# Second half of the q/k stack loads moved from slot 0 to slot 1 of a batch

### Which function is being tuned?

```python
x = x + attn(layernorm(x))     # attn ends in LN(proj + resid) * gamma + beta
x = x + ffn(layernorm(x))
# attn: scores = (q @ k.T) / sqrt(8), causal; softmax; @ v; @ w_proj + b_proj
# ffn:  probs = softmax(t @ Wr + br); gate = the top 2 of 16
#       out = sum_e gate_e * (relu(t @ W1_e + b1_e) @ W2_e + b2_e)
```

### Which lines change?

STB goes from place 4 of slot 0 to place 2 of slot 1. In SLOT, place `x` 4 stands behind `S` 8 and place `x` 2 behind `M`, so SyncE's order in a step becomes: row of maxima of slot 0, k parts out, first half, row of maxima of slot 1, second half, row of maxima of slot 2. No other engine's program has STB in it.

```diff
 EXTRA = {
     (0, 2): [("W12", 0), ("STA", 1)],
     (0, 3): [("XB0", -1), ("R", -2)],
-    (0, 4): [("STB", 1)],
     (0, 5): [("XB1", -1), ("TOP", -2)],
     (0, 6): [("A", -1), ("W13", 0)],
     (1, 0): [("PROJ", -1)],
-    (1, 2): [("C", -2), ("SCATTER0", -2), ("COPY", -2)],
+    (1, 2): [("STB", 1), ("C", -2), ("SCATTER0", -2), ("COPY", -2)],
```

### What does the profiler show before the change?

How to read it: one execution, slowest core, us unless ns; L and a number is a source line. 1 busy time by engine, 2 the same in 40 slices (tenths; PEclk the granted TensorE clock), 3 DMA queues, 4 the chain that set the end, 5 groups by cost and what they waited for, 6 DMA issues and landing times.

```text
span 686.8 us, 17040 instructions
## 1 busy us (share of the span) xinstructions
PE 527.7 (77%) x4293; PEld 345.8 (50%) x4326; DVE 447.8 (65%) x1402; ACT 379.9 (55%) x915; POOL 365.5 (53%) x577
## 2 busy tenths in 40 slices
PE   2168599799898897998895997722299999999940
PEld 0034255345354354454452453321199999999930
DVE  4267476668669668778675676154267777777726
ACT  4326477686685775876673677511055555555520
POOL 7113244554884875875875575754334454544444
PEclk9999899999999999999998899855589999999975
DMA  3425235145145244253286130533412222222228
GB/s 75 110 89 133 72 86 131 35 124 139 39 122 148 61 118 119 63 133 99 79 223 170 41 86 18 185 138 107 102 46 67 60 59 67 60 58 66 58 86 281
DMA packets 61937, 67.79 MB, mean 99 GB/s; under 512 B 8402, under 2 KB 52245, under 8 KB 59456
## 3 DMA queue, kind: packets, MB, share of 16 engines
q1 hardware_dynamic: 56128, 58.22, 31.1%
q0 software_dynamic: 4608, 8.47, 3.9%
q10 hardware_dynamic: 1152, 0.53, 0.4%
HBM read 44.63 MB, written 21.12 MB: 96 GB/s over the span
## 4 chain that ended last, share of the span: by engine, by line
PE 39%; DMA 19%; issue 13%; DVE 12%; POOL 8%; ACT 5%; SPq 1%; DVEq 1%; POOLq 1%; ACTq 0%
DMA result_rows<-yg,ydest 8%; PE pO L844 8%; PE pU L874 7%; DMA qs<-nmT 7%; PE pS L860 6%; PE pU L992 4%; PE pS L1002 4%; PE pU L878 3%; PE pM L832 2%; POOL pr L596 2%; POOL routed_rows L643 2%; PE pM L922 2%; ACT yg L790 1%; ACT z L686 1%; PE pM L947 1%
## 5 line engine op out<-in xcount | busy, mean ns | idle before, releaser
L700 ACT ACTIVATE pr<-pS 128x512 f32<-128x512 f32 (+1 forms) x352 | 188.9, 559 | 100.3 <-PE pS L860 73.4
L874 PE MATMUL pU<-ks,qs 96*128 96x512 bf16 (+3 forms) x512 | 120.2, 316 | 22.7 <-DMA ks<-k_parts 17.8
L656 POOL DMA_INDIRECT result_rows<-yg,ydest x80 | 78.8, 985 | 95.9 <-ACT yg L790 80.8
L844 PE MATMUL pO<-pr,va 128*9 128x512 f32 (+3 forms) x1024 | 96.9, 452 | 37.9 <-DMA qs<-nmT 22.5
L1063 DVE TENSOR_REDUCE nmax<-pU 128x2 f32<-128x1024 f32 x64 | 78.4, 1225 | 71.9 <-PE pU L878 70.4
L596 POOL TENSOR_SCALAR_AFFINE_SELECT pr<-pr 128x512 f32<-128x512 f32 x128 | 81.1, 638 | 64.6 <-ACT pr L700 61.3
L860 PE MATMUL pS<-qs,ks 128*128 128x256 bf16 (+3 forms) x480 | 109.3, 301 | 7.2 <-ACT pr L700 6.4
L643 POOL DMA_INDIRECT routed_rows<-rows,dest x64 | 65.5, 1024 | 55.8 <-DVE res_row L1181 36.0
L1002 PE MATMUL pS<-qs,xnT 128*128 x640 | 87.3, 280 | 0.3 <-issue 0.2
L874 PEld LDWEIGHTS pU<-ks,qs 96*128 96x128 bf16 x512 | 46.7, 101 | 80.8 <-issue 32.4
L860 PEld LDWEIGHTS pS<-qs,ks 128*128 128x128 bf16 x512 | 45.9, 99 | 76.0 <-ACT pr L700 33.1
(11 more groups left out here) (168 smaller groups left out, 852.1 us busy)
## 6 DMA issues: line engine op xcount, KB each, us to landing
ks<-k_parts SPq DMA_DIRECT2D x48, 192.0 KB
qs<-q_parts SPq DMA_DIRECT2D x16, 384.0 KB
xg<-routed_rows SPq DMA_DIRECT2D x80, 65.0 KB, 1.8
w1s<-L_ffn_W SPq DMA_DIRECT2D x4, 1024.0 KB, 6.9
ks<-result_rows SPq DMA_DIRECT2D x8, 512.0 KB, 7.0
q_parts<-parts SPq DMA_DIRECT2D x16, 192.0 KB, 2.8
k_parts<-parts SPq DMA_DIRECT2D x16, 192.0 KB, 2.7
qs<-q_parts SPq DMA_DIRECT2D x16, 192.0 KB
```

The source lines that it names most:

```text
L656: pool.indirect_dma_start(results[:, :], bass.IndirectOffsetOnAxis(ap=ydest[q][:, 0:1], axis=0), yg[q % 2][:, :], None, bounds_check=2 * B ...
L700: act.activation(prob_of[kb][:, h:h + nh, :], pS[:, (g + i) % 2, 0:nh * QN[kb]].rearrange("p (h q) -> p h q", h=nh), ACT.Exp, scale=SCALE) ...
L844: last = pe.matmul(pO[32 * h:32 * h + HD + 1, kb * P:T], va[pvp][:, kb, G * gm + h, :], prob_of[kb][:, h, :], start=(kb == 0), stop=(kb == ...
L874: pe.matmul(dst, qs[0:MROW, p1, h, qt * P:(qt + 1) * P], ks[0:MROW, p1, h, 0:(qt + 1) * P], start=start, stop=False, skip_group_check=True)
```

### How long did it take before?

| what | value |
|---|---|
| median of 3 runs | 686.7 us (685.23 to 689.4) |
| the profiled execution, own time | 688.54 us |
| its span | 686.8 us |
| granted TensorE clock, mean | 0.915 |
| busy, share of span: PE / DVE / ACT / POOL | 77% / 65% / 55% / 53% |
| queue q1 (hardware), share of 16 engines | 31.1% |
| chain that ended last, by engine | PE 39%, DMA 19%, issue 13%, DVE 12%, POOL 8%, ACT 5% |
| of it `qs<-nmT` (row of maxima) | 7% |

### What was expected?

The prediction took TensorE to set the pace, stopped once a batch by the q/k queue. From 686.7 us it took 22 of stops and added 4 of returning waits, 668.7; it predicted 668.5 us, range 661 to 679.

### Faster or slower?

New time over old: 0.9748, so faster.

Four runs of each side on one chip: median 688.03 us before (685.23 to 689.4; the 686.7 us above is the median of the first three), 670.31 us after (666.09 to 673.24). The ratio is 0.9748, 95% interval 0.9710 to 0.9786: faster by 2.5%, and 17.7 us between the medians.

A forecast was written before the change was run, and what follows sets the result against it.

The forecast's parts named there:

- the sum: Whole kernel: 22 us of stops go, 4 us return as other waits, 686.7 - 22 + 4 = 668.7 us.
- The stop and what holds the row: Start of slot 2: TensorE idles for slot 1's 12 KB row while stacks ahead drain; about 23.4 us in all.
- The row's new landing, and the next row: Slot 1's row in by about 217 or 218, before TensorE asks at 220.3; second half in by about 226.
- two stops a batch and 700 us: Slot 2's row held up by the second half, 2 us more at each of seven; slower by over 1%: 0.04.
- The remainder with the weights: Batch with expert weights: half the stacks goes, two megabytes stay, so 1.5 us of its 8.10 us stop stands.
- That TensorE sets the pace: Around the change TensorE sets the pace, standing still once in each batch for the q/k queue.
- what returns as other waits: Some of the 22 us returns as waits on ScalarE, GpSimd and the router chain, 4 us by estimate.
- The stop's price: Stops at slot 2's start counted by their length: about 23.4 us in all, of which 22 us go.

### Why the time came out as forecast, and where the sum was wrong

**Main cause.** The kernel is faster by 17.7 us (medians 688.03 and 670.31, ratio 0.9748) because in three of the seven batches that load stacks, batches 0, 1 and 6, the 12 KB row of maxima no longer waits behind the second half of the stack loads, 1,152 KB, so that TensorE does not stop, or in batch 6 stops for less, at the start of slot 2. With the new order in those three batches alone the kernel took 671.89 us, with it in the other four alone 691.39.

**The stop and what holds the row: right.** The forecast said that TensorE stands still once a batch for the row, and that the wait is the drain of the loads ahead of it. With one part of the second half moved behind the row (576 KB) and the other left ahead, the row of the first batch landed 7.1 or 7.8 us after its issue instead of 10.7; with no loads under way the same row was through within 1.9 us. What the forecast called the queue is better called the backlog of the transfer engines: with the row issued by ScalarE into a queue of its own the kernel took 687.79 us, ratio 0.9997, and the row landed 11.3 us after its issue in batch 0 and 11.6 in batch 6, against 10.7 and 13.0.

**The row's new landing, and the next row: right.** The forecast had the row back before TensorE asks for it, and the second half in close to slot 2's row, which has most of a slot to spare. After the change no batch stops for slot 1's row but the one with expert weights, and none for slot 2's: in batch 3 that row was issued at 213.48 us, and from 214 to 216 us the queue moved nothing but 51 packets of 0.01 MB together. The way in which the time would have been worse, two stops a batch and 700 us, did not happen.

**The remainder with the weights: somewhat small.** The forecast left 1.5 us of the 8.1 us stop standing; 2.9 were left. Two other kernels with the new order in that batch, with the old order kept in batches 2 to 5 or with one scatter moved, had 1.6 and 2.3 left. That it is the weights, which still stand ahead of the row, was not tested.

**That TensorE sets the pace: wrong in batches 2 to 5.** The forecast took TensorE to set the pace around the change and put 4 us by estimate for what returns as other waits. In batches 2 to 5 all 8.1 us of stops (1.59, 2.40, 2.69 and 1.46) came back: these batches took 196.99 us before and 197.32 after. There GpSimd needs 13.2 us from its first scatter of slot 1 to the selection that TensorE needs in slot 2, with the stop or without it. With one scatter taken out of that run of work it was 11.5 us, and the time from slot 2's copy to slot 3's fell to 12.7 us from 14.4 to 16.0; but the slot that received the scatter grew by 1.3 to 1.4 us, and the kernel took 672.25 us, no faster.

**The stop's price: a term was missing.** In batches 0, 1 and 6 each stop was worth more than its length: 19.4 us gained against 6.3 + 2.9 + 4.8 = 14.1 us of stop (4.8 is 7.73 less the 2.93 left, on the weight loads). The excess is the clock, which the forecast left out: from slot 2's first eight products to the next copy TensorE took 4.79, 5.15 and 6.14 us at a mean granted clock of 0.72, 0.67 and 0.55, and after the change the same 31 products took 3.56, 3.55 and 3.55 us at 1.00. That is 5.4 us. At 0.50, which is 1.2 GHz, the same eight products took 1.47 us instead of 0.83. The page "TensorE: Matmul & The Clock Gate" of the Trainium skill, section "Part 1: The HAM clock gate", tells of the same two levels.

So the stops that went were worth 22.2 us, as the sum had it (22), but 8.1 came back where the sum had 4, and the clock gave 5.4 where it had nothing. That is 19.5 us, against 19.35 measured up to the last copy in the two profiled executions; the medians, 17.7 us apart, are nearer to the forecast's 18. The forecast of 668.5 us is near the measured 670.31 because these two errors nearly cancel, and that is luck.

### What carries over to other kernels?

A small transfer that an engine waits for is held by the loads issued just ahead of it, and in this kernel a queue of its own did not help; issue bulk loads behind it when their reader is a slot or more away. Before adding up stops, look in each stage for the engine whose run of work spans the stop with no gap: where there was one, the stop was free and taking it away gained nothing. Where there was none, a stop of 2.9 to 8.1 us on TensorE also cost 1.2 to 2.6 us at the lower clock behind it.

### What did the runs show of the hardware?

- A 12 KB transfer issued from ScalarE into a queue with nothing else in it needed 11.55 us while SyncE's queue (q1) was draining its loads, and no more than 1.9 us with no loads under way. In the first case its first packet was seen only 4 us or more after the issue, and for these 4 us q1 took 100 and 103% of the 16 engines' time. But full engines are not needed for it: in batch 3 the row was issued at 215.73, q1 took 50 to 52% in both stretches of 2 us from 215 to 219, and the row's first packet came after 219.
- While the stacks drain before the change, from 206 to 220 us, q1 has 79% from 206 to 208 us and 107% from 210 to 212, soon after each half was issued, and 45 to 52% in the other five stretches of 2 us. The k loads and the smaller q load read 8 rows of the source each. The Trainium skill, page "DMA: Bandwidth & Descriptors", section "Rules for kernel authors", says that a transfer whose outermost dimension is below 16 is confined to at most that many engines; 50% agrees with 8 of 16, and no run here changed that shape.
- In the kernel after, the same wait of 2.5 us for GpSimd in slot 2 was followed by the full clock in one batch and by half of it in another, in one run: that is the difference between slots of 14.4 and 16.0 us. With only the q part of the second half moved behind the row it stayed at 0.50 for longer, and these slots took 17.2 us in three batches of four. What decides between them is not shown. The stretches in batch 3 there (granted clock is the third column from the right), and then those of batches 2 and 3 of the kernel after:

```profile
226.00:228.00 2.00, 1.32 (x8) 0.13 (x8) 0.00 (x0) 0.43 (x1) 2.00 (x3) 0.50 0.54 164
228.00:230.00 2.00, 2.00 (x14) 1.31 (x11) 0.63 (x2) 0.21 (x1) 1.77 (x3) 0.50 0.05 12
230.00:232.00 2.00, 2.00 (x12) 0.47 (x10) 1.22 (x9) 1.48 (x3) 1.57 (x6) 0.50 0.23 56
```

```profile
171.00:173.00 2.00, 1.08 (x9) 0.23 (x10) 0.00 (x0) 0.68 (x2) 1.97 (x3) 1.00 0.48 151
173.00:175.00 2.00, 1.85 (x20) 1.00 (x21) 0.73 (x2) 1.34 (x3) 2.00 (x4) 1.00 0.05 14
...
220.00:222.00 2.00, 1.47 (x10) 0.36 (x11) 0.00 (x0) 0.28 (x1) 2.00 (x3) 0.81 0.54 164
222.00:224.00 2.00, 1.80 (x11) 1.41 (x10) 0.87 (x2) 0.76 (x2) 1.77 (x3) 0.50 0.04 12
```
